# A two-layer adaLN kernel: query projection in 64-row pairs through ScalarE, key shift read from PSUM, a re-ordered opening, and new engine orders

**Trace summary.** One profiled execution on the slowest core, in us unless ns is written; L12 is line 12 of the kernel. 1 busy time (PEld: TensorE's weight loads), 2 busy tenths in 40 slices (PEclk: granted clock), 3 DMA queues, 4 the chain that ended last, 5 costly groups with the idle time before them and its releaser, 6 DMA issues.

```text
span 1022.4 us, 26914 instructions
## 1 busy us (share of the span) xinstructions
PE 948.9 (93%) x10872; PEld 720.2 (70%) x10872; DVE 801.0 (78%) x1953; ACT 654.9 (64%) x1244; POOL 357.4 (35%) x456
## 2 busy tenths in 40 slices
PE   5788899989999999889999999989999998999994
PEld 4565566677787776677878786667878775777783
DVE  2856549987889779986889779996879876988873
ACT  2453256779765566679766467679775556686773
POOL 0894002243331422143341232243233152535641
PEclk9879999989999999979999999999999999999997
DMA  9000010000000010000000010000000000000000
GB/s 338 2 2 1 1 42 2 2 2 2 2 2 2 12 43 1 2 2 2 2 12 2 12 43 2 1 2 2 2 2 13 12 12 12 2 2 12 3 2 21
DMA packets 15831, 16.14 MB, mean 16 GB/s; under 512 B 2013, under 2 KB 14301, under 8 KB 15325
## 3 DMA queue, kind: packets, MB, share of 16 engines
q1 hardware_dynamic: 15709, 14.43, 4.6%
HBM read 10.23 MB, written 2.10 MB: 12 GB/s over the span
## 4 chain that ended last, share of the span: by engine, by line
PE 65%; DVE 19%; ACT 7%; issue 5%; POOL 3%; DMA 0%; DVEq 0%; POOLq 0%; ACTq 0%; SPq 0%
PE ps L551 9%; PE ps L604 5%; PE ps L610 4%; PE ps L544 4%; PE ps L626 4%; PE ps L598 3%; PE ps L587 3%; PE ps L533 3%; PE ps L504 3%; PE ps L495 3%; PE ps L525 3%; PE ps L526 3%; PE ps L424 2%; PE ps L457 1%; PE ps L349 1%
## 5 line engine op out<-in xcount | busy, mean ns | idle before, releaser
L1293 POOL TENSOR_TENSOR gbase<-zhat,gamma 128x512 f32<-128x512 f32 x64 | 82.5, 1289 | 387.6 <-DVE scl L1080 381.2
L1301 POOL TENSOR_TENSOR zq_sqq<-zq_sqq,qinv 128x512 f32<-128x512 f32 x64 | 68.0, 1063 | 194.4 <-DVE qinv L1103 194.4
L772 ACT COPY w_sb<-ps 65x1024 f32<-65x1024 f32 x72 | 72.5, 1008 | 31.8 <-PE ps L604 31.1
L610 PE MATMUL ps<-h,pack_ttt 128*128 128x128 f32 x512 | 73.2, 288 | 6.9 <-DVE gbase L1083 6.9
L604 PEld LDWEIGHTS ps<-grad,k_sc 64*65 64x65 f32 x2048 | 68.6, 140 | 14.9 <-issue 11.8
L604 PE MATMUL ps<-grad,k_sc 64*65 64x64 f32 x2048 | 76.7, 226 | 2.2 <-DVE grad L1097 2.1
L551 PEld LDWEIGHTS ps<-w_sb,keys 65*64 65x64 f32 x2048 | 68.3, 143 | 14.8 <-issue 7.9
L551 PE MATMUL ps<-w_sb,keys 65*64 65x64 f32 x2048 | 75.6, 229 | 3.2 <-issue 1.9
L610 PEld LDWEIGHTS ps<-h,pack_ttt 128*128 128x128 f32 x512 | 66.5, 200 | 15.9 <-DVE gbase L1083 7.6
L551 PEld LDWEIGHTS ps<-w_sb,queries 65*64 65x64 f32 x2048 | 66.0, 140 | 12.8 <-issue 5.0
L551 PE MATMUL ps<-w_sb,queries 65*64 65x64 f32 x2048 | 73.5, 226 | 1.3 <-DVE stab L985 0.9
(11 more groups left out here) (246 smaller groups left out, 2391.3 us busy)
## 6 DMA issues: line engine op xcount, KB each, us to landing
x<-in_x SPq DMA_DIRECT2D x8, 256.0 KB, 4.1
xc<-x SPq DMA_DIRECT2D x16, 128.0 KB, 2.4
out_x<-xc SPq DMA_DIRECT2D x16, 128.0 KB, 2.4
pack_ttt<-in_ttt SPq DMA_DIRECT2D x1, 1216.0 KB
w_sb<-in_compose SPq DMA_DIRECT2D x1, 1024.0 KB, 7.4
keys<-in_gam_bet_rows SPq DMA_DIRECT2D x1, 1024.0 KB
pack_expert<-in_expert SPq DMA_DIRECT2D x1, 792.0 KB, 12.1
zq_sqq<-in_wmod SPq DMA_DIRECT2D x1, 768.0 KB, 4.4
```

The lines of the kernel that those rows point to most:

```text
L610: last = mm(bank[b][:, n * 128:(n + 1) * 128], w_q1[:, (4 * f + n) * 128:(4 * f + n + 1) * 128], chunk(p, j), start=True, stop=True)
L772: nc.scalar.copy(w_sb[:, f, :, :, :].rearrange("p b h d -> p (b h d)"), ps[0:C, 2 * f:2 * f + 2, :].rearrange("p a c -> p (a c)")).then_in ...
L1293: P.tensor_tensor(gbase[:, cols], zhat[:, cols], gamma2[:, cols], ALU.mult).then_inc(S["g_hat"], 1)
L1301: P.tensor_tensor(heads(zq_hat[:, cols]), heads(zq_hat[:, cols]), per_head(qinv[:, hs]), ALU.mult).then_inc(S["zq_ready"], 1)
```

**Starting point.**

| what | value |
|---|---|
| median of 3 runs | 1028.35 us (1028.29 to 1030.34) |
| the profiled execution, its own time | 1024.17 us |
| its span | 1022.4 us |
| TensorE (PE) busy | 948.9 us, 93% |
| VectorE (DVE) busy | 801.0 us, 78% |
| ScalarE (ACT) busy | 654.9 us, 64% |
| GpSimd (POOL) busy | 357.4 us, 35% |
| mean granted TensorE clock | 0.97 of full |

**Reference program.**

```python
xp = einsum(x * norm, proj)                 # [tokens, 16 heads, 32 features]
diag = 0.5 * norm**2 * sum(x**2)            # per token and head
stab = max(xp)  # query: per token and head; key: over all tokens and features of a head
features = exp(xp - diag - stab) + EPS_K
```

**Patch.** The query projection takes the key projection's form, the query shift works in SBUF, the key shift reads PSUM, the first statistics and LayerNorm of pair 0 come ahead of the modulation on VectorE, the composed matrices move into `start(0)`, the loads come in another order, 102 warm-up matmuls stand at 19 fills where 72 stood at 7, and the order strings of all engines are new (the code's other changes follow from these).

```diff
 WARM = {
-    "h2T1_0": 14, "umT1_0": 6, "h3T0_0": 4, "h3T1_0": 20, "fq11_0": 12, "o6_3": 8, "o7_3": 8,
+    "kb0_0": 4, "den0_0": 4, "f100_0": 4, "h2T1_0": 12, "umT1_0": 8, "f210_0": 4, "f200_0": 4, "h3T1_0": 12, "h3T0_0": 4, "kT_1": 2, "k1_2": 2, "zT_48": 4, "zq_53": 4, "z_61": 2, "o6_3": 2, "zq_63": 4, "r_6": 2, "h4_7": 16, "key_7": 8,
 }
...
             "mod": [(tile["cols"][:, :], a["cols"]), (s_wmod, a["wmod"])],
-            "compose": [(compose, a["compose"])],
-            "attn": [(tile["attn"][:, :], a["attn"]), (s_mask, a["c_proj_mask"]), (tile["rows"][:, :], a["rows"].partition_broadcast(128))],
+            "attn": [(tile["attn"][:, :], a["attn"])],
+            "rows": [(s_mask, a["c_proj_mask"]), (tile["rows"][:, :], a["rows"].partition_broadcast(128))],
             "attn2": [(tile["attn2"][:, :], a["attn2"])],
-            "expert": [(tile["expert"][:, :], a["expert"])],
             "ttt": [(tile["ttt"][:, :], a["ttt"]), (s_wv, a["wv1"]), (s_gam_bet, a["gam_bet_rows"].partition_broadcast(128)),
...
+            "expert": [(tile["expert"][:, :], a["expert"])],
+            "compose": [(compose, a["compose"])],
         }
...
                         end(last, b)
-                    if step == K_MAX:
...
-                    else:
-                        for t in range(T):
-                            b = begin(f"{name}{u}{t}_{p}")
-                            end(mm(bank[b], l[src][:, t * 128:(t + 1) * 128], proj_bd[:, :], start=True, stop=True), b)
+                    for n in range(2):
+                        into = [begin(f"{name}{u}{n}{r}_{p}") for r in range(2)]
+                        for t in range(2):
+                            for r in range(2):
+                                rows_r = slice(64 * r, 64 * r + 64)
+                                last = mm(bank[into[r]][:, 256 * t:256 * (t + 1)], l[src][rows_r, (2 * n + t) * 128:(2 * n + t + 1) * 128],
+                                          proj_bd[rows_r, 256 * r:256 * (r + 1)], start=True, stop=True)
+                                if t == 1:
+                                    end(last, into[r])
...
                 gate_row(begin(f"g_att_{p}"), p, 8, 0)
+                if p == 0:
+                    loaded(pe, "compose")
+                    b = begin("compose")
+                    for g in range(HP):
+                        mm(bank[b][:, 0:D], s_wqT[:, g, :], s_wo[:, g, :], start=(g == 0), stop=(g == HP - 1))
+                    for g in range(HP):
+                        last = mm(bank[b][:, D:2 * D], betaT[:, g:g + 1].broadcast_to([128, 128]), s_wo[:, g, :], start=(g == 0), stop=(g == HP - 1))
+                    end(last, b)
...
+                elif step == Q_SHIFT:
+                    for n in range(2):
+                        for r in range(2):
+                            src = filled(act, f"xq{u}{n}{r}_{p}").rearrange("p (t f) -> p t f", t=2)
+                            nc.scalar.copy(l["big"][:, 2 * n:2 * n + 2, 256 * r:256 * (r + 1)], src).then_inc(drained(f"xq{u}{n}{r}_{p}"), 1)
...
+            for u in range(2):
+                dve.wait_ge(x_loaded[u], 16)
+                norm_stats("ln1", u, x[:, u, :, :])
+            link0(V.tensor_tensor(rate[:, :], token_rate, alpha, ALU.add))
...
+            for u in range(2):
+                norm_apply("ln1", 0, u, x[:, u, :, :])
+            dve.wait_ge(pe_set, 1)
...
-                        src = filled(dve, f"xq{u}{t}_{p}").rearrange("p (h m) -> p h m", h=H0)
+                        for r in range(2):
+                            ready(dve, f"xq{u}{t // 2}{r}_{p}")
+                        src = l["big"][:, t, :].rearrange("p (h m) -> p h m", h=H0)
                         link(V.tensor_reduce(l["qmax"][:, t, :], src, AX, ALU.max))
...
-                        V.tensor_tensor(l["big"][:, t, :].rearrange("p (h m) -> p h m", h=H0), src,
-                                        l["qmax"][:, t, :].unsqueeze(2).broadcast_to([128, H0, M]), ALU.subtract)\
-                         .then_inc(drained(f"xq{u}{t}_{p}"), 1)
+                        V.tensor_tensor(src, src, l["qmax"][:, t, :].unsqueeze(2).broadcast_to([128, H0, M]), ALU.subtract)\
+                         .then_inc(S[f"q_shifted_{u}"], 1)
...
-                    src = filled(dve, f"kb{u}_{p}")
-                    V.tensor_copy(l["kmax"][:, :, :].rearrange("p t h -> p (t h)"), src[:, 0:T * H0]).then_inc(drained(f"kb{u}_{p}"), 1)
-                    ready(dve, f"kb{u}_{p}")
+                    shift = filled(dve, f"kb{u}_{p}")[:, 0:T * H0].rearrange("p (t g h) -> p t g h", t=T, g=G)
```

More of the change, by code:

```diff
@@ L621, in attended @@
                 b = begin(f"o{j}_{p}")
+                if p == 0 and j == 0:
+                    ready("compose")
                 for f in range(2):
@@ L765, in layer0 @@
                                          bias=mod_all[:, 6, c:c + 1], scale=mod_all[:, 7, c:c + 1]).then_inc(drained(f"h3T{u}_{p}"), 1)
[L766 removed]
+                if step in roots and (p or step != LN1_STATS):
                     name = roots[step]
@@ L943, in add_row @@
                 ready(dve, f"{name}{u}_{p}")
+            loaded(dve, "mod")
+            dve.wait_ge(act_set, 1)
+            V.tensor_tensor(s_sig[:, :, :], cT, s_sig[:, :, :], ALU.mult).then_inc(dve_set, 1)
+            for u in range(2):
+                dve.wait_ge(x_loaded[u], 16)
+                norm_stats("ln1", u, x[:, u, :, :])
+            link0(V.tensor_tensor(rate[:, :], token_rate, alpha, ALU.add))
+            link0(V.tensor_scalar(rate[:, :], rate[:, :], 0.0, -ROOT_HD / HD, ALU.max, ALU.mult))
+            V.tensor_scalar(mu_r, mu_r, -1.0, None, ALU.add)
+            V.tensor_scalar(mu_k, mu_k, -1.0, None, ALU.add)
+            for u in range(2):
+                norm_apply("ln1", 0, u, x[:, u, :, :])
+            dve.wait_ge(pe_set, 1)
+            link0(V.tensor_copy(mod_all[:, :, :].rearrange("p k b -> p (k b)"), bank[7][:, 0:12 * B]))
+            of3 = mod_all[:, :, :].rearrange("p (g three) b -> p g three b", three=3)
+            V.tensor_scalar(of3[:, :, 1, :], of3[:, :, 1, :], 1.0, None, ALU.add)
+            gv, sign, size = of3[:, :, 2, :], s_gate[:, 0, :, :], s_gate[:, 1, :, :]
+            V.tensor_scalar(sign, gv, 0.0, 2.0, ALU.is_ge, ALU.mult)
+            link0(V.tensor_scalar(size, gv, -1.0, None, ALU.mult))
+            link0(V.tensor_tensor(size, size, gv, ALU.max))
+            link0(V.tensor_scalar(size, size, 0.25, None, ALU.max))
+            last = V.scalar_tensor_tensor(gv, sign, -1.0, size, ALU.add, ALU.mult)
+            last.then_inc(dve_set, 1)
+            loaded(dve, "attn")
+            loaded(dve, "rows")
+            V.tensor_tensor(proj_bd, proj_bd, s_mask, ALU.mult).then_inc(dve_set, 1)
+            dve.wait_ge(dve_set, 3)
+            dve.wait_ge(pool_set, N_LAYER0_SET)
             biased = [0, 0]
```

138 lines of the change are left out of this document (56 added, 82 removed).

**Effect.** Run time went down by 1.3%.

The changed kernel takes 1015.77 us (median of four runs, 1014.48 to 1018.32). The kernel before took 1029.34 us on the same chip (four runs, 1028.29 to 1032.87). The ratio is 0.9872, with a 95% interval of 0.9832 to 0.9913: faster by 1.3%. The forecast was 1012 us, 1000 to 1026; the own range of the likeliest case, 1006 to 1018, holds it too. The profiled execution, the fastest of the four, took 1014.48 us, its span 1012.7 us.

What follows compares the result with a forecast made beforehand. VectorE bounds the stretch holding the shifts, and TensorE's waits bring low clock. Terms -7.2, -0.5, +2, -9.4, -2, +0.4 sum to -16.7: 1007.5 us on the profile, 1011.7 against the median, said as 1012, range 1000 to 1026.

Steps and rivals of the forecast that it cites:

- Opening: Start of the kernel: ScalarE's first modulated LayerNorm starts at 13.7 us instead of 20.89, -7.2 us, ends -7.2 and -5.9.
- Layer 0 of pair 0: Stage after the opening: shorter projection against added copies and changed subtractions, -0.5 us, bounds -3.2 and +2.3.
- Composed matrices: In `start(0)`: 32 passes cost 4.1 us, half hidden in TensorE's gaps, +2 us, ends 0 and 4.1.
- The key shift in the middle parts: Three middle parts: shorter `K_SHIFT` removes line 610's waits and low clock; -9.4 us, half of 18.9, ends 0 and -18.9.
- The step to the clock: Middle parts: without line 610's waits nothing lets the clock fall, gaining another 12.0 us of the 18.9.
- if the new orders only move the low clock elsewhere: Sign named beforehand that the forecast is wrong: low-clock stretches shift to other places under the new orders.
- Query pairs: Six middle sequences: -9 us of TensorE work against 5.9 us of bank waits; -2 us taken, ends 0 and -9.
- the second rival: Exposure changes sides: in the middle, query shift loses what key shift gains, middle terms 0, total -5.3, 1023 us; chance 0.20.
- The sign for the copies: Forecast is wrong if VectorE waits over 1 us a sequence for ScalarE's query copies.
- New orders: Order strings of all engines: no term of their own; they could collect the freed TensorE time or lose it.
- End and last pair: Last stage: moved and added warm-ups, shorter lines 638 and 643; +0.4 us, ends -2.3 and +5.
- ScalarE as the gate: Rival, middle sequences: VectorE idles 2.4 us each for four ScalarE copies, +14.3, total +9, 1037 us; chance 0.08.

Runs made afterwards that it cites:

- e10: The changed kernel again, unchanged, timed beside the other runs: 1015.20 us, ratio 0.9871 to the kernel before.
- e1: The kernel before with the opening's edits alone (early statistics, new load order, composed matrices in `start(0)`), old orders: 1022.42 us, ratio 0.9933.
- e11: The changed kernel with the composed matrices moved from `start(0)` into TensorE's 8.1 us wait before the first sequence's shift product: 1011.37 us, ratio 0.9826.
- e4: The changed kernel without the key shift edit (maxima copied to SBUF again), new orders kept: 1024.24 us, ratio 0.9952 to the kernel before.
- e3: The changed kernel without query pairs (full-array query projection read by VectorE from PSUM), new orders kept: 1023.74 us, ratio 0.9945 to the kernel before.
- e6: The kernel before with the query pairs alone, evicted by ScalarE, old orders but one ScalarE step moved: 1049.17 us, ratio 1.0173.
- e5: All edits of the change with the kernel before's orders, bank sequence and warm-ups, but one ScalarE step moved: 1033.70 us, ratio 1.0037 to the kernel before.
- e9: The changed kernel without the key shift edit and the query pairs; new orders, banks, warm-ups and opening stay: 1037.13 us, ratio 1.0092 to the kernel before.
- e7: The changed kernel with the warm-ups of the kernel before: 1015.19 us, ratio 0.9850 to the kernel before.
- e8: The changed kernel with warm-ups inside the two longest waits and, at the end, line 643's bank claimed before its wait: 1011.86 us, ratio 0.9827.
- e12: e11 with 12 warm-ups ahead of the shift product and the tail edit of e8: 1007.86 us, ratio 0.9796 to the kernel before.
- e2: The kernel before with the key shift edit alone (subtraction reads PSUM, copy to SBUF gone), old orders: 1022.94 us, ratio 0.9941.

**Why the prediction was right, and where it was not.**

**The total.** -16.7 us by the sum; -13.6 us by the medians of the result, -13.2 by those of e10. Profile against profile it is -9.7 only, since the profiled execution of before lay 4 to 5 us under its median, as the prediction reckoned, and that of after 1.3. By medians e1 gives -6.4 for the opening with the composed matrices, -5.2 in the sum; the rest was to bring -11.5 and brought -6.6 to -7.2. Those 7 us are the difference of two large effects, one of which the sum had at nothing (see the new orders below): that they lie as near as they do is in part luck.

**Opening, -7.2.** -7.6 (20.89 to 13.32). Right, and its table load was hidden.

**Layer 0 of pair 0, -0.5, ends -3.2 and +2.3.** +2.9 and +4.2 in the two traces: outside. (The lower end is no sum of the terms named for it: -1.5, -0.2 and -1.1 are -2.8.) e1 shows some 3 us of it with the opening alone, 1.8 of them up to the first shift product. I had let the query's subtractions grow, but had not seen that a preparation of GpSimd which moves with the opening also swells the 128x16 additions, nor that the clock can fall once more. In the change the first shift product comes 33.3 us after the modulation, where e1 has 28.5; why, and what makes up the rest of the 2.9 to 4.2 us, is open.

**Composed matrices, +2, ends 0 and 4.1.** The upper end: e1 lost 3.6 us in the first middle part, e11 won 3.8 us by moving them.

**The key shift in the middle parts, -9.4 of 18.9.** The cause was right (four subtractions in 2.5 us, line 610's waits gone), and its size with the new orders too: 8.5 us between e4 and the change. The step to the clock, 12.0 of the 18.9 us, holds in the old orders only, where 24.0 us of low clock became 10.3. In the change they are 20.6 us in one trace and 34 in the other, at other places, which is a sign that the prediction itself named for being wrong ("if the new orders only move the low clock elsewhere").

**Query pairs, -2 of 9.** Mis-sized, and its sign hangs on the orders: 8.0 us gained with the new ones (e3), 19.6 lost with the old (e6). The loss that I added for it, 6.6 us of slower query subtractions, did not come. In the middle parts they take 0.69 us as before; all the growth lies in layer 0 of pair 0, where eight took 7.4 us for 5.5 beside GpSimd. The rule of the Trainium skill, "SBUF — State Buffer", section Who interferes with whom, holds as far as a row shows it: the two-SBUF form grew where GpSimd worked beside it. It decides nothing in the middle, where the subtractions show no growth. So the second rival was out. The sign for the copies did not come either: VectorE waited 6.2 us for them in all eight sequences, under 1 us each.

**New orders, no term.** This is the step that failed. "They could collect the freed TensorE time or lose it" was put at 0. They carry the result: with the same edits they are worth 18 us (e5 against the change), without the two middle edits they cost 14.7 us (e1 against e9). My two middle terms, -9.4 and -2, had assumed orders that fit; with the orders that I had read the edits bring +11.3 us. Their effects are no sum: -5.9 and +19.6 in the old orders; in the new ones each is worth about 8 us beside the other, but both together 21.9 us (e9 against e10), 5 more than 8.0 and 8.5.

**End and last pair, +0.4.** +0.4 in sum, and with the old warm-ups (e7) the stage is as long, so the terms cancelled rather than came true. The eight warm-ups behind the wait were booked at +1.7; they took 3.59 us, and e8 and e12 win 3.5 us with them inside the wait. ("The other 20" are 22 by the diff.)

**The rivals.** ScalarE as the gate did not come in the change. What the trace of e5 shows is near it, but other: not ScalarE's copies ahead of a square, but two banks wanted at once, one held by a product for a busy VectorE, and a bank held through the key shift. In e6 the first of these is part of the loss at most. What stays open is why the clock falls at one of several like places in one execution and not in the next.

**What to carry to other kernels.**

Price an edit together with the order it runs in: a faster engine in a fixed order arrives early, and what it then meets (a bank still held by a product whose reader stands behind other work) can cost more than it saved. A copy that "only" moves data out of PSUM also frees the bank; when it goes, ask who is next in that bank. Look for work of known length that has no deadline and put it, rather than warm-ups, into the longest wait; and claim the bank before the wait, so that what is laid in front of a product lies inside the wait and not behind it.

**What the runs showed of the hardware.**

A warm-up of 128x512 took 3.62/16 = 0.23 us at the high level (989.97 us of the trace after) and 3.59/8 = 0.45 us behind a wait of 3.4 us. A 128x16 addition of VectorE with both operands in SBUF takes 0.17 us alone and up to 0.77 us while GpSimd prepares constants (e1), and a 128x512 subtraction of that form 0.69 and up to 1.17 (the change); with one operand in PSUM the 128x512 subtraction stays at 0.67 to 0.69 us beside GpSimd (e1, e2). GpSimd's product `gbase` took 1.71 us beside the key's subtractions from SBUF and 1.26 beside those from PSUM (e2). One program's executions differed by 9 us with their mean clock (0.967 to 0.977), and one of its stretches ran at 1.00 in one and 0.66 in another.
